# A two-layer attention sandwich on one core: new issue order, the v product as a step of its own, a turned input in half tiles, doubled residual buffers

## The chip, the cores and the metric

The kernel runs on one core of one Trainium2 chip. What counts is the device time of one execution in microseconds (us). The kernel before took 1726.62 us, the median of three runs (1726.5 to 1730.4).

## The reference

The input is 16 batches of 512 rows of 128 numbers. Each batch passes through two sandwiches: a causal linear attention (16 heads of 8) and then two layers of windowed softmax attention (8 heads of 64, windows of 64) with a gated feed-forward net. All of it is float32.

```python
x = x + layernorm(linear_attention(layernorm(x)))
x = x + layernorm(two_layers(layernorm(x)))

def layer(x, ...):
    h = shift_token(x)                  # columns 64..127 of each row come from the row before
    q, k, v = split(h @ wqkv, 3)
    q, k = rotary_xpos(l2norm(q) * qs, l2norm(k) * ksc)
    x = x + local_attention(q, k, v) @ wo
    h = layernorm(shift_token(x)) * lg + lb
    a, g = split(h @ w1 + b1, 2)
    return x + (a * gelu(g)) @ w2 + b2
```

## The kernel before, in words

Everything is cut into **steps**. A step has a kind, a layer, a tile j (0 to 3, a tile is 128 rows of a batch) and a batch n (0 to 15). The kinds of the linear stage are `ln_in, yt, aqkv, at, aq, as, ao, awo` and others, those of the two layers `h, qkv, qkt, s, pt, o, wo, h2t, w1, w2` and others, those of the last stage `ln_out, bring, add_out, store`. Each engine has a list of its steps, written out before the run: `order_of` (L228) adds a start of the stage for each batch (`STARTS`, L105) to a time of the step (`TIMES`, L111) and sorts. These numbers only sort. An engine issues its steps in this order and none overtakes another; semaphores carry the dependences. So steps of up to five batches are mixed: while batch n is in its linear stage, n-1 is in layer 0, n-2 and n-3 are in layer 1, and n-4 in the last stage.

TensorE writes its products into eight banks of PSUM. `banks_of` (L243) walks TensorE's list and gives each product the bank that comes free first by its tables: the time of the step that has it plus `HOLD` (L198). In the run, `take` (L611) makes TensorE wait until the last user's reader has released the bank (`RELEASED`, L452). Since TensorE's list is in order, a bank that is released late stops all that TensorE has behind it.

What the change touches, step by step:

- `h` (TensorE L712): four transposes of 128x128 turn the layer's input `x_res` into one bank. ScalarE's `h` (L923) copies it to `h_cols` as float16, VectorE's `lower_h` (L1156) subtracts to get the low half. The token shift is done here, so each is split in two operations: partitions 0 to 63 as they are, partitions 64 to 127 one column to the right.
- `qkv` (L723): for each tile three products q, k, v, each of three passes into its own bank. q's and k's banks are released by VectorE's `rotate` (L1189), v's by ScalarE's `values` (L947), which stands at another place in ScalarE's list. v then goes by DMA (`v_up`, `v_down`) to `v_even`, which `mix` (step `o`) waits for.
- `at` (L645) and `aq` (L662): `at` takes a bank for the denominator, the state and the turned k; `aq` later turns q into the same bank. ScalarE's `aq` (L912) copies both turned tiles out, and only this releases the bank.
- `y_cols` holds the turned input of the linear stage and then its output; ScalarE's `yt` (L865) waits until GpSimd's `add_mid` (L1347) of the batch before has read it.
- `x_res`, `x_att` are one buffer for a layer, `h2_cols` and `hidden` one for both layers; `add_attention` (L1224) waits for the batch before's `w2`.
- `add_out` (GpSimd L1352): four operations, one for a tile, normalize `x_fin`; a fifth adds `x_back`.

Of the kernel before, what the change touches and what calls it, by code (L numbers as in the profile page):

```python
# [8 lines left out]
B, T, D = 16, 512, 128  # L9
P = 128  # L10
# [81 lines left out]
class Step:  # L92
# [8 lines left out]
    def name(self):  # L101
# [4 lines left out]
    "linear": [-8186, 93342, 194240, 294699, 395525, 496035, 596866, 697868, 798705, 899492, 1000049, 1101185, 1202146, 1302847, 1403762, 1504353],  # L106
    0: [-7501, 93175, 193569, 294364, 394844, 495865, 596872, 697482, 798296, 899009, 1000045, 1101040, 1201770, 1302572, 1403137, 1504259],
    1: [-7646, 93092, 193718, 294379, 395328, 496121, 596906, 697583, 798524, 899499, 1000324, 1101257, 1201825, 1302475, 1402995, 1503262],
    "out": [-13924, 88401, 189642, 289871, 391588, 492444, 592962, 692067, 794240, 895240, 996277, 1099115, 1194579, 1293989, 1427163, 1532813],
# [3 lines left out]
        "yt": [[11620]],  # L113
        "aqkv": [[30918, 34300, 35888, 46174]],
        "at": [[40893, 54980, 69537, 70106]],
        "aq": [[48277, 59369, 76545, 78672]],
        "as": [[60693, 64584, 82321, 85210]],
        "ao": [[62916, 70218, 87299, 92579]],
        "awo": [[95730]],
        "h": [[136220], [260254]],  # L120
        "qkv": [[141293, 141708, 150980, 155470], [265604, 270461, 276927, 288606]],
        "qkt": [[146554, 154814, 155605, 164217], [276700, 284485, 289430, 304718]],
# [7 lines left out]
    },  # L130
    "vector": {
        "ln_in": [[-7606]],
        "arope": [[22387, 25633, 30276, 43580]],
        "phi": [[27370, 32777, 69753, 75760]],
        "den": [[35383, 69194, 85902, 88532]],
        "mask": [[79757, 81548, 101211, 104399]],
        "ln_attn": [[111913]],
        "norm_attn": [[114208]],
        "ln_mid": [[116980]],
        "h": [[127486], [278620]],  # L140
        "ss": [[132451, 140757, 145021, 163722], [284767, 287480, 295065, 309842]],
        "norms": [[133197, 143058, 147499, 175379], [285964, 294347, 303987, 311425]],
        "rope": [[133185, 142728, 146495, 167156], [284902, 291041, 302637, 310517]],
        "max": [[146248, 165263, 172528, 184621], [303949, 313172, 317934, 328119]],
        "rden": [[154783, 170497, 181417, 189125], [308458, 314428, 323320, 332308]],
        "wo": [[178707, 185159, 197051, 204679], [325243, 332370, 341387, 350868]],
        "ln_ffn": [[212779], [382439]],
        "h2t": [[226828], [387181]],
        "gate": [[236485, 240356, 241996], [393466, 393546, 394875]],
        "w2": [[258622], [423183]],  # L150
        "ln_out": [[434343]],
    },
    "scalar": {
        "norm_in": [[12101]],
        "yt": [[20783]],
        "av": [[24918, 28722, 33974, 42247]],
        "phi": [[29853, 35522, 49309, 51041]],
        "slots": [[49756, 50253, 80155, 80842]],
        "aq": [[45764, 56520, 97359, 100197]],
        "ao": [[61032, 81451, 112531, 113960]],  # L160
        "norm_mid": [[127053]],
        "h": [[129993], [257914]],
        "sq": [[135237, 138560, 144668, 148403], [267178, 279296, 294180, 312173]],
        "v": [[136011, 138137, 158782, 161835], [267301, 282034, 318671, 337603]],
        "guess": [[137218, 140754, 147430, 153627], [277102, 284138, 304829, 313796]],
        "qkt": [[142791, 147666, 154519, 162546], [295044, 309695, 312759, 319622]],
        "exps": [[147493, 154717, 159583, 179351], [310962, 316688, 325793, 335317]],
        "pt": [[155204, 159339, 170964, 188533], [315065, 321169, 329524, 340480]],
        "o": [[158308, 161010, 182841, 203921], [319473, 328195, 337583, 347201]],
        "norm_ffn": [[218534], [370628]],  # L170
        "h2t": [[225830], [377882]],
        "gelu": [[238377, 239496, 240556], [385161, 386575, 388205]],
    },
    "gpsimd": {
        "r_in": [[649]],
        "ar": [[28363, 29672, 34235, 46464]],
        "aden": [[35067, 53185, 81569, 90043]],
        "expand": [[52391, 67022, 100237, 101962]],
        "r_attn": [[115592]],
        "add_mid": [[125560]],  # L180
# [1274 lines left out]
```

## Time and profile before

| | |
|---|---|
| median of the runs | 1726.62 us |
| the profiled execution | 1727.47 us, its span 1725.3 us |
| TensorE matmul busy | 1473.8 us, 85% |
| ScalarE busy | 1366.6 us, 79% |
| VectorE busy | 1343.9 us, 78% |
| GpSimd busy | 1183.8 us, 69% |
| TensorE's granted clock, mean | 0.97 |
| chain that ended last | PE 38%, DVE 22%, ACT 19%, issue 11%, POOL 8% |

PE is TensorE, DVE VectorE, ACT ScalarE, POOL GpSimd, PEld TensorE's weight loads, SP the DMA queue's engine. Busy time is the union of an engine's instructions. The chain that ended last is followed back from the last instruction, at each step to what released it; when it moves through all engines, none of them alone sets the time.

### The profile page before, as it was taken

The numbers are of one execution on the slowest core, as the hardware profiler recorded it, in microseconds if no ns is written. First come the engines' busy times: TensorE is split into PE (matmuls) and PEld (weight loads), VectorE is DVE, ScalarE is ACT, GpSimd is POOL, SyncE is SP. The second block draws the span as 40 slices with busy tenths as digits, with TensorE's granted clock in tenths as the row PEclk, the third lists the DMA queues.
The fourth block names the chain that finished last, engine by engine and source line by source line (L and its number), as shares of the span: only waits on it lengthen the run. The fifth ranks groups of instructions, "written<-read, shape, count | busy, mean of one in ns | idle before, by whom it ended". The sixth has DMA issues, their size and how long they took to land.

```text
span 1725.3 us, 60692 instructions
## 1 busy us (share of the span) xinstructions
PE 1473.8 (85%) x23132; PEld 1063.4 (62%) x23132; DVE 1343.9 (78%) x3798; ACT 1366.6 (79%) x4375; POOL 1183.8 (69%) x1238
## 2 busy tenths in 40 slices
PE   4687889898989989889998988998998989898773
PEld 3364666666666666666666666666666666665552
DVE  4667878788888878798887888888787888877552
ACT  3366788887979888797988889798988879788671
POOL 2365767678686767877676787867677786768363
PEclk8699999999999999999999999999999999999996
DMA  3001011021111112110111112011111211111201
GB/s 118 23 15 29 21 27 42 21 57 27 41 27 27 48 33 51 27 48 21 26 48 36 48 27 50 22 31 41 36 48 27 57 27 35 23 30 44 48 17 37
DMA packets 93247, 62.97 MB, mean 36 GB/s; under 512 B 42868, under 2 KB 77856, under 8 KB 92960
## 3 DMA queue, kind: packets, MB, share of 16 engines
q1 hardware_dynamic: 92960, 59.09, 14.1%
q8 instruction: 187, 3.06, 0.8%
q14 instruction: 100, 0.82, 0.2%
HBM read 12.92 MB, written 8.39 MB: 12 GB/s over the span
## 4 chain that ended last, share of the span: by engine, by line
PE 38%; DVE 22%; ACT 19%; issue 11%; POOL 8%; DMA 1%; SPq 1%; POOLq 0%; ACTq 0%; DVEq 0%
ACT probs L977 7%; PE bank L731 6%; PE bank L840 3%; DVE s_low L1213 3%; PE bank L796 3%; PE bank L698 3%; PE bank L745 3%; PE bank L765 3%; DVE qk_sum L1171 2%; DVE qk_tmp L1201 2%; DVE qk_rows L1197 2%; PE bank L807 2%; POOL probs L1405 2%; DVE qk_step L1182 2%; PE bank L677 2%
## 5 line engine op out<-in xcount | busy, mean ns | idle before, releaser
L1392 POOL TENSOR_TENSOR qk_rows<-qk_rows,qk_tmp 128x512 f32<-128x512 f32 x256 | 325.7, 1272 | 113.6 <-DVE qk_tmp L1201 113.5
L977 ACT ACTIVATE probs<-bank,s_low 128x128 f32<-128x128 f32 x1024 | 360.7, 390 | 13.6 <-DVE s_low L1213 13.2
L1405 POOL TENSOR_TENSOR probs<-probs,s_rden 128x512 f32<-128x512 f32 x256 | 261.3, 1042 | 138.3 <-DVE s_rden L1222 138.0
L1395 POOL TENSOR_TENSOR qk_rows<-qk_rows,qk_rnorm 128x512 f32<-128x512 f32 x256 | 268.7, 1050 | 100.8 <-DVE qk_rnorm L1186 90.7
L731 PE MATMUL bank<-wqkv_sb,h_cols 128*128 128x512 f16 x1152 | 275.7, 386 | 22.4 <-ACT probs L977 10.6
L977 ACT ACTIVATION_READ_ACCUMULATOR probs<-bank,s_low 128x1 f32 x1024 | 235.7, 230 | 0.0
L863 ACT ACTIVATE qk_cols<-bank 128x512 f32<-128x512 f32 x256 | 138.9, 596 | 82.7 <-PE bank L745 81.1
L731 PEld LDWEIGHTS bank<-wqkv_sb,h_cols 128*128 128x128 f16 x1152 | 105.3, 99 | 157.4 <-issue 32.8
L1213 DVE TENSOR_REDUCE s_low<-bank 128x4 f32<-128x512 f32 x256 | 164.1, 683 | 37.3 <-PE bank L765 37.2
L1171 DVE TENSOR_REDUCE qk_sum<-qk_rows 128x16 f32<-128x1024 f32 x128 | 155.3, 1213 | 35.5 <-ACT qk_rows L935 34.5
L1201 DVE TENSOR_TENSOR qk_tmp<-bank,rope 128x512 f32<-128x512 f32 x256 | 174.5, 681 | 1.1 <-POOL qk_rows L1392 1.1
L863 ACT ACTIVATE probs_t<-bank 128x512 f32<-128x512 f32 x256 | 138.9, 595 | 45.2 <-PE bank L779 44.8
L1197 DVE TENSOR_TENSOR qk_rows<-bank,rope 128x512 f32<-128x512 f32 x256 | 173.7, 678 | 0.0
L807 PE MATMUL bank<-wo_sb,o_cols 128*128 128x128 f32 x1024 | 147.5, 288 | 14.1 <-ACT v_rows L955 10.1
L935 ACT ACTIVATE qk_rows<-bank 128x512 f32<-128x512 f32 x256 | 144.7, 611 | 12.9 <-PE bank L731 11.1
L807 PEld LDWEIGHTS bank<-wo_sb,o_cols 128*128 128x128 f32 x1024 | 130.1, 196 | 36.3 <-ACT v_rows L955 18.7
L796 PE MATMUL bank<-probs_t,v_even 128*64 128x64 f32 x2048 | 133.4, 229 | 11.1 <-DMA v_even<-v_rows 5.2
L1151 DVE TENSOR_TENSOR room<-bank,const 128x256 f32<-128x256 f32 x256 | 90.8, 418 | 60.4 <-PE bank L677 60.3
L828 PE MATMUL bank<-h_cols,w_sb 128*128 128x512 f16 (+1 forms) x576 | 136.1, 386 | 1.6 <-ACT h_cols L863 0.7
L765 PE MATMUL bank<-qk_cols 64*64 64x128 f32 x4096 | 134.8, 270 | 0.0
L796 PE MATMUL bank<-probs_t,v_rows 128*64 128x64 f32 x2048 | 128.2, 223 | 0.0
L765 PEld LDWEIGHTS bank<-qk_cols 64*64 64x64 f32 x4096 | 122.0, 134 | 8.9 <-issue 0.2
(154 smaller groups left out, 3381.4 us busy)
## 6 DMA issues: line engine op xcount, KB each, us to landing
v_even<-v_rows SPq DMA_DIRECT2D x224, 128.0 KB, 2.3
x_in<-in_L_attn_x SPq DMA_DIRECT2D x16, 256.0 KB, 3.0
kept_rows<-x_in SPq DMA_DIRECT2D x16, 256.0 KB, 3.2
h_rows<-x_att SPq DMA_DIRECT2D x32, 128.0 KB
x_back<-kept_rows SPq DMA_DIRECT2D x16, 256.0 KB, 3.2
out<-x_back SPq DMA_DIRECT2D x16, 256.0 KB, 2.7
h_rows<-x_att SPq DMA_DIRECT2D x32, 112.0 KB
hidden<-in_L_ffn_wqkv SPq DMA_DIRECT2D x1, 768.0 KB
```

What stands on the lines that cost most here:

```text
L731: mm = pe.matmul(to[:, :], h_cols[st.l][:, x_half, st.j * P:(st.j + 1) * P], wqkv_sb[:, st.l, w_half, w * INNER:(w + 1) * INNER], start=(n ...
L765: mm = pe.matmul(to[half][w * WIN:(w + 1) * WIN, c * P:(c + 1) * P], qk_cols[st.l][rows, c, q_at + w * WIN:q_at + (w + 1) * WIN], qk_cols[ ...
L796: mm = pe.matmul(to[half * DH:(half + 1) * DH, c * P + w * WIN:c * P + (w + 1) * WIN], values[l][:, a, head * DH:(head + 1) * DH], probs_t ...
L807: mm = pe.matmul(to[:, 0:D], o_cols[st.l][:, c * P:(c + 1) * P], wo_sb[:, st.l, c, :], start=(c == 0), stop=(c == PAIRS - 1))
L863: return act.activation(to, of, ACT.Copy)
L977: act.activation(probs[st.l][:, a, n, :], bank[b[half]][:, c * P:(c + 1) * P], ACT.Exp, bias=s_low[st.l][:, a, n:n + 1], accum_out=s_sum[s ...
L1197: dve.tensor_tensor(heads64(qk_rows[l][:, a, w, :]), heads64(of), cos.unsqueeze(1).to_broadcast([P, HEADS, DH]), ALU.mult).then_inc(dve_ro ...
L1201: dve.tensor_tensor(qk_tmp[l][:, w, :].rearrange("p (h t c) -> p h t c", t=2, c=DH // 2), of.rearrange("p (h t c) -> p h t c", t=2, c=DH / ...
L1213: dve.tensor_reduce(s_low[st.l][:, a, half * PAIRS:(half + 1) * PAIRS], pair_of(bank[b[half]][:, :]), AX.X, ALU.max, negate=True).then_inc ...
L1392: pool.tensor_tensor(rows(w), rows(w), qk_tmp[l][:, w, :], ALU.add).then_inc(pool_qk.of(st), 1)
L1395: pool.tensor_tensor(heads64(rows(w)), heads64(rows(w)), qk_rnorm[l][:, a, w * HEADS:(w + 1) * HEADS].unsqueeze(2).to_broadcast([P, HEADS, ...
L1405: pool.tensor_tensor(probs[l][:, a, mine, :], probs[l][:, a, mine, :], s_rden[l][:, a, mine].unsqueeze(2).to_broadcast([P, PAIRS, P]), ALU ...
```

## The change

- All of `STARTS` and `TIMES` is new, so the order of every engine is, though the stages overlap in the same way. All of `HOLD` is 0: a product now takes the bank whose last use began longest ago.
- `v` is a step of its own on TensorE with one bank; `qkv` takes two.
- The turned k moves from `at` to `aq`, where both transposes go into a bank of `aq`'s own. `at`'s bank is released by VectorE's second operation of `den` (L1136), `aq`'s by ScalarE's copy.
- `h` makes the shifted layout itself: for each tile one transpose of 128x64 and one product of 128x64 with the identity that lands one column later in partitions 64 to 127, and two small products at the ends. ScalarE and VectorE then need one operation of 128x512 each in place of two.
- `y_cols`, `x_att` and layer 1's input (`x_second`) get two buffers by batch, `h2_cols` and `hidden` one for each layer; the waits on them go one batch further back.
- `add_out` normalizes with two operations of 128x512 with broadcast operands in place of four of 128x128.
- Two clears of `h_cols` at the start are gone, one of `hidden` is added, and the DMA scratch of the build is set to 1024.

```diff
-    "linear": [-8186, 93342, 194240, 294699, ...
+    "linear": [-15426, 85468, 189088, 288471, ...
...
-        x_res = per_layer("x_res", [P, NT, D])
-        x_att = per_layer("x_att", [P, NT, D])
+        x_first = sb("x_first", [P, NT, D])
+        x_second = sb("x_second", [P, 2, NT, D])
+        x_att = per_layer("x_att", [P, 2, NT, D])
...
-            "yt": [(act_yt, 1)], "aqkv": [(dve_arope, 2)], "at": [(act_at, 1)],
+            "yt": [(act_yt, 1)], "aqkv": [(dve_arope, 2)], "at": [(dve_aden, 2)], "aq": [(act_at, 1)],
-            "h": [(dve_h, 2)], "qkv": [(dve_rope, 4), (dve_rope, 2), (act_v, 1)],
+            "h": [(dve_h, 1)], "qkv": [(dve_rope, 4), (dve_rope, 2)], "v": [(act_v, 1)],
...
                 def aq(st, banks):
-                    to = bank[banks_by_name["at", 0, st.j, st.n][0]]
+                    to = take(banks, 0)
                     pe.wait_ge(*pool_aq.at(st))
-                    pe.transpose(to[:, P:2 * P], la_phi[:, st.j, 0:D], ident).then_inc(pe_aq.of(st), 1)
+                    pe.transpose(to[:, 0:P], la_phi[:, st.j, 0:D], ident)
+                    pe.transpose(to[:, P:2 * P], la_phi[:, st.j, D:2 * D], ident).then_inc(pe_aq.of(st), 1)
...
                 def h(st, banks):
+                    rows = x_res(st.l, st.n)
+                    pe.matmul(to[DH:P, 0:2], rows[:, 0, DH:D], qk_cols[st.l][:, 0, 0:2], ...)
                     for j in range(NT):
-                        mm = pe.transpose(to[:, j * P:(j + 1) * P], x_res[st.l][:, j, :], ident)
+                        n = P if j < NT - 1 else P - 2
+                        pe.transpose(to[0:DH, j * P:(j + 1) * P], rows[:, j, 0:DH], ident)
+                        pe.matmul(to[DH:P, j * P + 1:j * P + 1 + n], rows[:, j, DH:D], ident[:, 0:n], ...)
+                    mm = pe.matmul(to[DH:P, T - 2:T], rows[:, NT - 1, DH:D], ident[:, P - 3:P - 1], ...)
...
+                def v(st, banks):
+                    pe.wait_ge(*act_h.at(st))
+                    pe.wait_ge(*dve_h.at(st))
+                    product(st, 2, take(banks, 0)).then_inc(pe_v.of(st), 1)
...
-                    act.wait_ge(*pool_xmid.at(st, back=1))
-                    copy(y_cols[:, :], bank[b[0]][:, :]).then_inc(act_yt.of(st), 1)
+                    act.wait_ge(*pool_xmid.at(st, back=2))
+                    copy(y_cols[:, st.n % 2, :], bank[b[0]][:, :]).then_inc(act_yt.of(st), 1)
...
-                    copy(to[0:DH, 0, :], bank[b[0]][0:DH, :]).then_inc(act_h.of(st), 1)
-                    copy(to[DH:P, 0, 1:T], bank[b[0]][DH:P, 0:T - 1]).then_inc(act_h.of(st), 1)
+                    copy(h_cols[st.l][:, 0, :], bank[b[0]][:, :]).then_inc(act_h.of(st), 1)
...
-                    dve.wait_ge(*dve_w2.at(st, back=1))
+                    dve.wait_ge(*dve_w2.at(st, back=2))
...
-                    for j in range(NT):
-                        pool.tensor_scalar(x_fin[:, j, :], x_fin[:, j, :], ln_mv["out"][0][:, j, 0:1],
-                                           ln_rstd["out"][0][:, j:j + 1], ALU.subtract, ALU.mult).then_inc(pool_fin.of(st), 1)
+                    spread = lambda of: of.to_broadcast([P, NT, D])
+                    pool.tensor_tensor(x_fin[:, :, :], x_fin[:, :, :], spread(ln_mv["out"][0][:, :, 0:1]),
+                                       ALU.subtract).then_inc(pool_fin.of(st), 1)
+                    pool.wait_ge(*pool_fin.at(st, 1))
+                    pool.tensor_tensor(x_fin[:, :, :], x_fin[:, :, :], spread(ln_rstd["out"][0][:, :].unsqueeze(2)),
+                                       ALU.mult).then_inc(pool_fin.of(st), 1)
```

Around the changed steps, the new tensor list of the steady stretch reads `v0.0(-1) wo1.2(-3) at.0(0) o1.3(-3) qkt0.0(-1) qkv0.2(-1) aq.0(0) wo1.3(-3) aqkv.3(0) h1.0(-2) s0.0(-1) qkt0.1(-1) at.1(0) s0.1(-1)`, the kind with its layer, the tile and, in brackets, how many batches behind.

## Rows read from the trace of the kernel before

**Rows 1.** The page: busy time, forty slices of the span, shares of the last chain.
```profile
PE 1473.8 (85%) x23132; PEld 1063.4 (62%) x23132; DVE 1343.9 (78%) x3798; ACT 1366.6 (79%) x4375; POOL 1183.8 (69%) x1238
PE   4687889898989989889998988998998989898773
PEclk8699999999999999999999999999999999999996
...
PE 38%; DVE 22%; ACT 19%; issue 11%; POOL 8%; DMA 1%; SPq 1%; POOLq 0%; ACTq 0%; DVEq 0%
```
**Rows 2.** Busy time of each engine (instructions), clock, DMA share, GB/s, by stretches.
```profile
0.00:100.00 100.00, 58.73 (x606) 37.61 (x606) 55.62 (x197) 37.57 (x109) 36.10 (x58) 0.76 0.21 61
1600.00:1700.00 100.00, 67.80 (x884) 49.15 (x884) 45.91 (x131) 59.96 (x188) 45.06 (x45) 0.87 0.14 33
...
701.80:1396.80 695.00, 627.75 (x10111) 456.28 (x10110) 583.25 (x1639) 593.96 (x1912) 515.02 (x532) 1.00 0.15 37
```
**Rows 3.** Timeline of VectorE: start, length, what; the first step of batches 8 and 15.
```profile
701.83 0.87 DVE L1055 BATCH_NORM_STATS2 ln_stats_in<-x_in 128x6 f32<-128x128 f32 x4
...
1396.84 0.86 DVE L1055 BATCH_NORM_STATS2 ln_stats_in<-x_in 128x6 f32<-128x128 f32 x4
```
**Rows 4.** TensorE's waits, 700 to 1400 us: in total, times, longest.
```profile
PE bank L677 <- POOL room L1374: 10.7, 7, 1.6
PE bank L779 <- ACT qk_cols L863: 8.6, 7, 1.2
PE bank L816 <- ACT y_cols L863: 8.0, 7, 1.1
PE bank L677 <- DVE h_cols L1162: 7.5, 7, 1.1
PE bank L731 <- ACT probs L977: 6.5, 7, 1.1
PE bank L807 <- ACT v_rows L955: 5.4, 14, 0.8
PE bank L649 <- ACT qk_cols L863: 5.2, 7, 0.7
```
**Rows 5.** Timeline: layer 1's products and v's copy, tile 3 of batch 6, tile 0 of 7.
```profile
811.47 1.92 PE L731 MATMUL bank<-wqkv_sb,h_cols 128*128 128x512 f16 x8
...
843.63 0.62 ACT L955 ACTIVATE v_rows<-bank 128x512 f32<-128x512 f32 x1
...
879.48 2.12 PE L731 MATMUL bank<-wqkv_sb,h_cols 128*128 128x512 f16 x9
...
881.63 0.60 ACT L955 ACTIVATE v_rows<-bank 128x512 f32<-128x512 f32 x1
```
**Rows 6.** Timeline: `at`, the state's read, `aq` and its copy, one tile.
```profile
888.49 0.61 PE L658 MATMUL bank<-la_v,la_phi 128*128 128x128 f32 x4
...
891.40 0.42 DVE L1136 TENSOR_TENSOR la_state<-bank,const 128x256 f32<-128x256 f32 x1
...
900.93 0.27 PE L666 MATMUL bank<-const,la_phi 128*128 128x128 f32 x1
...
901.93 0.40 ACT L863 ACTIVATE la_qk_cols<-bank 128x256 f32<-128x256 f32 x1
```
**Rows 7.** Groups by form: copies, subtractions and GpSimd's operations; busy, mean ns, idle before.
```profile
L863 ACT ACTIVATE h_cols<-bank 64x512 f16<-64x512 f32 x32 | 18.9, 589 | 6.9 <-PE bank L720 6.9
L863 ACT ACTIVATE h_cols<-bank 64x511 f16<-64x511 f32 x32 | 18.9, 592 | 0.8
L863 ACT ACTIVATE h_cols<-bank 128x512 f16<-128x512 f32 x32 | 20.1, 628 | 4.9 <-PE bank L816 4.7
L1160 DVE TENSOR_TENSOR h_cols<-bank,h_cols 64x512 f16<-64x512 f32 x32 | 21.7, 677 | 8.4 <-ACT h_cols L863 8.4
L1162 DVE TENSOR_TENSOR h_cols<-bank,h_cols 64x511 f16<-64x511 f32 x32 | 22.2, 694 | 1.0
L1232 DVE TENSOR_TENSOR h_cols<-bank,h_cols 128x512 f16<-128x512 f32 x32 | 21.9, 684 | 4.9 <-ACT h_cols L863 4.9
L1355 POOL TENSOR_SCALAR x_fin<-x_fin,ln_mv_out,ln_rstd_out 128x128 f32<-128x128 f32 x64 | 50.2, 797 | 0.1
L1395 POOL TENSOR_TENSOR qk_rows<-qk_rows,qk_rnorm 128x512 f32<-128x512 f32 x256 | 268.7, 1050 | 100.8 <-DVE qk_rnorm L1186 90.7
```
**Rows 8.** The chain that ended last, TensorE's pieces: start, length, instructions.
```profile
918.55 0.79 PE bank L698 x53
919.34 1.09 PE bank L708 x8
920.43 1.08 PE bank L796 x32
921.51 2.88 PE bank L840 x24
...
984.50 0.44 PE bank L816 x4
984.93 1.94 PE bank L731 x9
```
**Rows 9.** Timeline: layer 0's scores of tile 1, batch 8, and their readers.
```profile
863.98 1.04 PE L765 MATMUL bank<-qk_cols 64*64 64x128 f32 x32
...
865.30 1.28 DVE L1213 TENSOR_REDUCE s_low<-bank 128x4 f32<-128x512 f32 x2
...
867.17 0.37 ACT L977 ACTIVATE probs<-bank,s_low 128x128 f32<-128x128 f32 x1
...
869.82 0.26 ACT L977 ACTIVATION_READ_ACCUMULATOR probs<-bank,s_low 128x1 f32 x1
```
**Rows 10.** The chain that ended last, two pieces of the last 140 us.
```profile
1596.66 4.16 DMA v_even<-v_rows
...
1683.67 3.79 DMA v_even<-v_rows
```
**Rows 11.** Timeline of the last microseconds.
```profile
1718.11 3.14 POOL L1355 TENSOR_SCALAR x_fin<-x_fin,ln_mv_out,ln_rstd_out 128x128 f32<-128x128 f32 x4
1721.33 1.26 POOL L1359 TENSOR_TENSOR x_back<-x_fin,x_back 128x512 f32<-128x512 f32 x1
1722.62 0.38 SPq L540 DMA_DIRECT2D out<-x_back  x1
```
**Rows 12.** DMA issues of the page: kB each, median us to landing.
```profile
v_even<-v_rows SPq DMA_DIRECT2D x224, 128.0 KB, 2.3
```

More of the change, by code:

```diff
@@ L143 @@
[L143 to L150, printed above, removed]
@@ L152 @@
+        "ln_out": [[269019]],
     },
     "scalar": {
[L154 to L163, printed above, removed]
@@ L493, in build @@
         LOADS = [1 + 1 + 1 + 1 + 1 + 1 + 6 + 2 + 2 + (1 if l == 0 else 0) for l in range(DEPTH)]
-        ZEROED = 18
-        READY = [2 + 4 * NT + (4 if l == 0 else 0) for l in range(DEPTH)]
+        ZEROED = 16
+        READY = [3 + 4 * NT + (3 if l == 0 else 0) for l in range(DEPTH)]
         BIASES_WITH = ("aqkv", 0, NT - 1, 1)
@@ L507, in build @@
         pair_of = lambda t: t.rearrange("p (c n) -> p c n", c=PAIRS)
-        turns = [st for _, st in order["tensor"] if st.kind == "h2t"]
-        turn_at = {(st.l, st.n): at for at, st in enumerate(turns)}
-        def ffn_turns(st):
-            at = turn_at[st.l, st.n]
-            return [(before.l, before.n) for before in turns[max(at - 1, 0):at]]
         with nc.Block() as block:
@@ new lines, in h, with product @@
+                    mm = pe.matmul(to[DH:P, T - 2:T], rows[:, NT - 1, DH:D], ident[:, P - 3:P - 1], start=True, stop=True,
+                                   skip_group_check=True)
+                    mm.then_inc(pe_h.of(st), 1)
+                def product(st, w, to):
+                    for n, (x_half, w_half) in enumerate(PASSES):
+                        if x_half == 1 and w == 0:
+                            pe.wait_ge(*dve_h.at(st))
+                        mm = pe.matmul(to[:, :], h_cols[st.l][:, x_half, st.j * P:(st.j + 1) * P],
+                                       wqkv_sb[:, st.l, w_half, w * INNER:(w + 1) * INNER],
+                                       start=(n == 0), stop=(n == 2))
+                    return mm
@@ L723, in qkv @@
                 def qkv(st, banks):
                     pe.wait_ge(*act_h.at(st))
-                    for w in range(3):
-                        to = take(banks, w)
-                        for n, (x_half, w_half) in enumerate(PASSES):
-                            if x_half == 1 and w == 0:
-                                pe.wait_ge(*dve_h.at(st))
-                            mm = pe.matmul(to[:, :], h_cols[st.l][:, x_half, st.j * P:(st.j + 1) * P],
-                                           wqkv_sb[:, st.l, w_half, w * INNER:(w + 1) * INNER],
-                                           start=(n == 0), stop=(n == 2))
-                        mm.then_inc(pe_qkv.of(st), 1)
+                    for w in range(2):
+                        product(st, w, take(banks, w)).then_inc(pe_qkv.of(st), 1)
@@ L914, in aq @@
                     act.wait_ge(*pe_ao.at(st, back=2))
-                    copy(la_qk_cols[:, st.j % 2, :], bank[b[0]][:, P:3 * P]).then_inc(act_at.of(st), 1)
+                    copy(la_qk_cols[:, st.j % 2, :], bank[b[0]][:, 0:2 * P]).then_inc(act_at.of(st), 1)
                 def out_linear(st, b):
@@ L995, in h2t @@
                     act.wait_ge(*pe_h2t.at(st))
-                    for l, n in ffn_turns(st):
-                        turn = Step("w1", l, 2, n)
-                        act.wait_ge(*pe_w1.at(turn))
-                    copy(h2_cols[:, 0, :], bank[b[0]][:, :]).then_inc(act_h2t.of(st), 1)
+                    act.wait_ge(*pe_w1.at(st.of("w1", 2), back=3))
+                    copy(h2_cols[st.l][:, 0, :], bank[b[0]][:, :]).then_inc(act_h2t.of(st), 1)
                 def gelu(st, b):
@@ L1006, in gelu @@
                     act.wait_ge(*pe_w1.at(st, 1))
-                    for l, m in ffn_turns(st):
-                        turn = Step("w2", l, 0, m)
-                        act.wait_ge(*pe_w2.at(turn))
-                    act.activation(hidden[0:n, c, :], bank[b[0]][0:n, :], ACT.Gelu, scale=1 / W_SCALE,
+                    act.wait_ge(*pe_w2.at(st, back=1))
+                    act.activation(hidden[st.l][0:n, c, :], bank[b[0]][0:n, :], ACT.Gelu, scale=1 / W_SCALE,
                                    bias=b1_cols[0:n, st.l, 1, c:c + 1]).then_inc(act_gelu.of(st), 1)
```

235 lines of the change are left out of this document (129 added, 106 removed), and 26 rows, old and new, of tables (HOLD, TIMES).

## The prediction, made before the changed kernel was run

> **What bounds the kernel now.** I read the page first, for busy shares and slices [rows 1], then busy time by stretches [rows 2], the start of two batches [rows 3], TensorE's waits [rows 4], and single steps on the timeline. The kernel fills for some 200 us, then repeats one pattern per batch, then drains [rows 1, 2]. From batch 8 to 15 VectorE's first step moves from 701.83 to 1396.84 us, 7 batches, so **99.3 us a batch** [rows 3]. In those 695 us TensorE is busy 627.75, ScalarE 593.96, VectorE 583.25, GpSimd 515.02, at full clock [rows 2]: 89.7, 84.9, 83.3 and 73.6 us a batch. TensorE is fullest, and yet idle 9.6 us a batch. Its waits say for what [rows 4]. A wait names the engine that came last. Where that engine's tile is not an operand of the waiting product, it was the reader of the bank that the product wants. Six rows are of that kind: L779 (turned probabilities) behind the copy of turned q and k, L816 behind the copy to `y_cols`, L677 behind the subtraction of `h`, L731 behind the exponentials, L807 behind v's copy, L649 behind the copy of q and k. They sum to 41.2 us in 7 batches, **5.9 us a batch of waits for banks**. One row is an operand (L677 behind GpSimd's expansion, 10.7 us, 1.5 a batch). The other 2.2 us are small pieces.
>
> Why banks are short: I paired the k-th product with the k-th read of its bank, from first instruction to last read, over batches 4 to 11. q holds its bank 8.5 us and k little less (64 steps), scores 7.4 (64, second half), v 14.0 (64), `at` 11.4 (32), a turned tile 2.3. Summed over all 140 uses a batch this is 661 us, of the 8 x 99.3 = 794 that the banks have: 6.7 of 8 are taken on average. The worst v waits 32.8 us from product to end of copy [rows 5]. In `at`, the state is read 3.4 us after the start of the step, but the bank is held 14 us until the turned q is copied [rows 6].
>
> **The change, part by part.** The sum is made against the profiled execution, 1727.47 us with a span of 1725.3; the median is 0.9 us below it.
>
> *v as a step of its own, k in `aq`'s bank, HOLD 0.* No product is added. A v that is made when it is wanted can be read as fast as the quickest of today, which take 2.8 us from the start of all three products [rows 5]; with a queue on ScalarE I take 3.5 for 14.0, which frees 84 bank-us a batch. `at` falls to the 3.4 of its state and `aq` adds about 2, some 24 less. So 661 becomes about 553, 5.6 banks of 8. Against that, the bank of longest ago comes back after 8 uses, of now 144 a batch: 8 x 99.3 / 144 = 5.5 us on average, the same for short and long users. For a turned tile (read after 2.3 us) that is more than it needs, for scores and for q and k it is less. What is won is between 0 and the whole 5.9 us a batch. I take half, **-2.95 us a batch**, since the short users make up most of the six rows by what they wait for (copies of q and k, `y_cols`, `h`), but the long ones stay.
>
> *y_cols doubled.* It is in those 5.9: the bank that L816 waits for is released by a copy that waits for GpSimd's add, 1.1 us a batch [rows 4]. Doubling the residuals, `h2_cols` and `hidden` takes away waits that show in none of the rows of TensorE; their cover is the order, which put each writer behind its reader. Nothing, and with the new order never a loss.
>
> *h on TensorE.* Today 4 transposes of 128x128, 0.44 us as in the like step of L816 [rows 8]. After: 4 transposes of 128x64 and 6 float32 products. A float32 product shows as two instructions (8 in 1.09 us for the 4 of L708, 0.136 each), so 16 in all. No row has a 64-wide product that moves 128 columns. Bounds: the 64-wide ones of L796, 32 in 1.08 us or 0.034 each [rows 8], give 0.54; the full ones of L708 give 16 x 0.136 = 2.2. Taken: 12 at 0.10 and the four tiny ones at 0.034, 1.3 us, between the two since the width is that of one and the moved columns are those of the other. So +0.9 a step, **+1.8 us a batch**, from +0.2 to +3.5. I count it in full, as TensorE is the fullest engine.
>
> *h on ScalarE and VectorE.* From 589 + 592 to 628 ns and from 677 + 694 to 684 ns, 32 times [rows 7]: (18.9 + 18.9 - 20.1)/16 = 1.1 and (21.7 + 22.2 - 21.9)/16 = 1.4 us less a batch. Both lie beside TensorE most of the time. The chain that ended last runs 19% on ScalarE and 22% on VectorE [rows 1], so I count those shares: 0.2 + 0.3 = **-0.5 us a batch**.
>
> *Output rows.* Four of 797 ns become two of about 1050, the broadcast product of L1395 [rows 7]: 1.0 us a batch less on GpSimd, which is busy 74% and not the bound. Nothing, except at the very end, where the four are the path [rows 11]: -1.0 once.
>
> *The new order* keeps the stages' overlap. TensorE's list puts `v` late, for v of tile 1 in layer 0 eight steps ahead of its `o`, 6.7 us of products by the lengths of these steps in the trace. In the drain these steps are thin, and there v's transfer already ends two waits, 4.16 and 3.79 us long [rows 10]; v is now later in both. I take +3 us once. The three `h` on the path of fill and drain save one copy and one subtraction each and pay the turn: 3 x (0.9 - 0.59 - 0.69) = -1. The queue of SP gets the same transfers; the bound on its new order is that of the `v` rival below.
>
> **Sum.** -2.95 + 1.8 - 0.5 = -1.65 us a batch, times the 15 starts after the first: -25. The ends: -1 + 3 - 1 = +1. 1727.5 - 25 + 1 = 1703.5, at the median **1703 us**.
>
> By itself stands what the Trainium skill says in TensorEngine Tiling (Array Packing), Restrictions: column tiling disables transpose mode for float32 input. By that the four half transposes of `h` would be ordinary float32 products, and the turn would cost near the upper bound; that result is the second rival. No row of before has such a transpose, so nothing here speaks for it or against it.
>
> **Rivals.**
> 1. *The banks free TensorE wholly.* All 5.9 us go: -5.9 + 1.8 - 0.5 = -4.6 a batch, -69, 1658 us. For it: 108 bank-us freed. Against: TensorE would be busy 91.5 of 94.7 us, and the others 88% and more, in lists that can't overtake.
> 2. *The half tiles cost as full float32 products.* +3.5 in place of +1.8: -2.95 + 3.5 - 0.5 = 0, 1728 us, no change. For it: the moved columns are as many as at L708. Against: narrow tiles of L796 overlap in pairs at a quarter of the price.
> 3. *Slower: the ring of banks.* With HOLD 0 the scores' second bank is asked for 5.5 us after it was taken. Today it is held 7.4: the example goes from the start of the product at 863.98 to the last exponential's end at 870.08, 6.1 us [rows 9]. If ScalarE and VectorE are no quicker, TensorE waits 8 x 1.9 = 15 us a batch there, and with the operand waits of 1.5 is idle 16.7 instead of 9.6. With h that is +9 a batch at worst; a wait gives time to all banks held at the time, so I take a third, +3, 45 in all: 1772 us. It decides from the point where TensorE's idle time passes 9.6 - 1.8 + 0.5 = 8.3 us a batch, which is a mean hold of 6.3 us. Against: the shortest possible hold is 1.04 + 1.28 + 2.9 = 5.2, product, maxima and eight exponentials [rows 9].
> 4. *v comes too late.* Product 0.6, copy 0.6, issue and transfer about 3 [rows 12] are 4.2 us, and ScalarE's queue adds. Two `o` steps a batch that wait 1.2 us each would cost 2.4, and -1.65 becomes +0.75: 1739 us. Against: 6.7 us of products between.
>
> **How the numbers follow.** Forecast 0.42, wholly freed banks 0.20, dear half tiles 0.13, ring of banks 0.15, late v 0.10. A measurement of this kernel tells about 0.3%, 5 us, from no change. Faster: 0.42 + 0.20 + 0.03 of the second rival (where the banks give more than half) + 0.03 of the fourth = 0.68. Same: 0.07 + 0.03 = 0.10. Slower: 0.03 + 0.15 + 0.04 = 0.22. The forecast's own range is 1688 to 1718, a third of a us per batch either way for h and two thirds for the banks. The range goes up to 1755, which leaves out half of the ring, and down to 1662, which leaves out half of the first rival.
>
> **What would show it.** A batch of 97.6 us between first steps from batch 8 to 15; TensorE's busy time up by 1 to 3 us a batch; the six bank rows near half of 41 us, and new rows that name exponentials or the rotation's `qk_tmp` where the third rival holds; `h` on the chain of about 1.3 us, 2.2 for the second rival; v's copy within 4 us of its product; waits of L796 for `v_even` in the steady part for the fourth. I am wrong if the batch stays at 99.3 us although the bank waits are gone: then order and hand-overs between engines set the pace, not the banks.

## The result, and the profile after

The changed kernel takes **1708.7 us**, the median of three runs (1708.49 to 1709.25), against 1726.62 before: the ratio is 0.9896, with a 95% interval from 0.9872 to 0.9919. That is faster, by 17.9 us, inside the range and 5.7 us above the forecast of 1703. The page of its profiled execution (1708.7 us, span 1706.9), with the lines that answer to [rows 1]:

```profile
PE 1517.4 (89%) x23516; PEld 1088.1 (64%) x23516; DVE 1280.2 (75%) x3767; ACT 1332.1 (78%) x4343; POOL 1161.5 (68%) x1204
...
PE   3678899999989999999999999999999899998864
...
PEclk9789999999999999999999999999999999999987
...
PE 58%; ACT 17%; DVE 10%; issue 9%; POOL 4%; SPq 1%; DMA 1%; ACTq 0%; POOLq 0%; DVEq 0%
```

TensorE's share of the last chain goes from 38% to 58%, VectorE's from 22% to 10%: the kernel is now bound more by one engine and less by hand-overs. But the slices show that this doesn't begin at once: the first three are emptier than in [rows 1] (3, 6, 7 for 4, 6, 8). Next the first step of batches 8 and 15 on VectorE's timeline, which answers to [rows 3]:

```profile
701.12 0.87 DVE L1069 BATCH_NORM_STATS2 ln_stats_in<-x_in 128x6 f32<-128x128 f32 x4
...
1378.14 0.86 DVE L1069 BATCH_NORM_STATS2 ln_stats_in<-x_in 128x6 f32<-128x128 f32 x4
```

Seven batches take 677.0 us, **96.7 us a batch** in place of 99.3. Batch 8 starts at the same time as before, although each batch is 2.6 us shorter. The starts of the other batches say why. From the first start to the fourth it is 194.0 us before and 208.2 after, **14.2 us lost in the fill**. The twelve that follow take 1192.5 and 1160.1 us, **32.4 us won**. From the last start to the end it is 328.5 and 328.8, no difference. With a first start 0.5 us earlier these make up the 18.4 us by which the spans differ. Busy time by stretches, the columns as in [rows 2]:

```profile
0.00:100.00 100.00, 51.07 (x474) 31.30 (x475) 45.79 (x169) 28.32 (x76) 27.66 (x47) 0.85 0.19 55
1600.00:1700.00 100.00, 68.30 (x775) 45.68 (x772) 41.08 (x113) 52.70 (x144) 38.88 (x38) 0.88 0.12 30
701.10:1378.10 677.00, 642.01 (x10278) 465.42 (x10277) 553.41 (x1625) 577.62 (x1899) 505.79 (x519) 1.00 0.16 38
```

A batch now has 91.7 us of TensorE (89.7 before), 82.5 of ScalarE (84.9), 79.1 of VectorE (83.3) and 72.3 of GpSimd (73.6). TensorE's idle time fell from 9.6 to 5.0 us. TensorE's waits from 700 to 1400 us, in total, times and longest, answer to [rows 4]:

```profile
PE bank L797 <- issue: 7.7, 8, 1.2
PE bank L763 <- POOL qk_rows L1408: 5.6, 7, 1.0
PE bank L678 <- DVE room L1165: 4.9, 8, 0.7
PE bank L814 <- ACT probs_t L881: 3.8, 7, 0.6
PE bank L737 <- DVE qk_tmp L1212: 3.7, 7, 0.5
PE bank L678 <- issue: 2.8, 7, 0.5
PE bank L678 <- DVE hidden L1253: 2.7, 7, 0.6
```

The six bank rows of before are gone. What waits for a reader that is not an operand is L678 behind `room` and behind `hidden`, and L737 behind `qk_tmp`: 11.3 us, 1.6 a batch in place of 5.9. The 5.9 is too low, for by the same rule one more row of before belongs to it (L745 turns q and k, and `qk_tmp` is not its operand):

```profile
PE bank L745 <- DVE qk_tmp L1201: 4.5, 7, 1.0
```

With it the kernel before waits 6.5 us a batch for banks. The two rows of `issue` in the changed kernel, 10.5 us, are idle time for which the profile shows no cause. The steps that the change touches, grouped by form (busy, mean ns, idle before), answer to [rows 7]:

```profile
L726 PE MATMUL bank<-const,x_first 128*64 128x128 f32 x96 | 21.6, 307 | 0.0
L725 PE MATMUL bank<-const,x_first 128*64 128x128 f32 x64 | 19.6, 307 | 0.0
L881 ACT ACTIVATE h_cols<-bank 128x512 f16<-128x512 f32 x64 | 38.3, 598 | 66.6 <-PE bank L728 61.5 <-PE bank L834 5.1
L1174 DVE TENSOR_TENSOR h_cols<-bank,h_cols 128x512 f16<-128x512 f32 x32 | 22.0, 688 | 30.4 <-ACT h_cols L881 30.3
L1365 POOL TENSOR_TENSOR x_fin<-x_fin,ln_mv_out 128x512 f32<-128x512 f32 x16 | 16.7, 1044 | 0.2
```

ScalarE, VectorE and GpSimd got what was counted: one operation of 598 ns, one of 688, two of about 1042. The half transposes (L725) are 64 in a layer, 4 a step: one instruction each, as the whole ones of before. And `h` on TensorE's timeline, layer 0 of batch 8:

```profile
741.43 0.23 PE L721 MATMUL bank<-qk_cols,x_first 128*64 128x2 f32 x2
741.59 0.30 PE L725 MATMUL bank<-const,x_first 128*64 128x128 f32 x1
741.82 0.43 PE L726 MATMUL bank<-const,x_first 128*64 128x128 f32 x2
742.18 0.30 PE L725 MATMUL bank<-const,x_first 128*64 128x128 f32 x1
```

From start to start a transpose takes 0.23 us and a product 0.36, the pair 0.59, against 0.11 for a whole transpose of 128x128 (four in 0.44, [rows 8]). Between 300 and 1400 us, from its first instruction to that of the next step, `h` takes **2.59 us** in layer 0 and **2.64** in layer 1. In the kernel before it was 0.44 to 0.88 us, waits for the next step included, with a median of 0.74.

### The profile page after: what moved, and what is told of

It reads as the page before. It is cut to its first block, busy times and chain, and to the rows that moved or that the text cites. A ratio compares the mean times of both kernels' runs of the same rounds, so it can differ in the third digit from the quotient of the medians.

```text
span 1706.9 us, 61593 instructions
## 1 busy us (share of the span) xinstructions
PE 1517.4 (89%) x23516; PEld 1088.1 (64%) x23516; DVE 1280.2 (75%) x3767; ACT 1332.1 (78%) x4343; POOL 1161.5 (68%) x1204
## 4 chain that ended last, share of the span: by engine, by line
PE 58%; ACT 17%; DVE 10%; issue 9%; POOL 4%; SPq 1%; DMA 1%; ACTq 0%; POOLq 0%; DVEq 0%
ACT probs L995 7%; PE bank L737 6%; PE bank L814 6%; PE bank L783 6%; PE bank L825 5%; PE bank L846 4%; PE bank L699 3%; PE bank L858 3%; PE bank L726 3%; PE bank L797 3%; PE bank L678 3%; ACT qk_rows L953 2%; PE bank L777 2%; PE bank L763 2%; PE bank L642 2%
## 5 line engine op out<-in xcount | busy, mean ns | idle before, releaser
L737 PE MATMUL bank<-wqkv_sb,h_cols 128*128 128x512 f16 x1152 | 292.4, 385 | 10.9 <-DVE qk_tmp L1212 7.3
L995 ACT ACTIVATION_READ_ACCUMULATOR probs<-bank,s_low 128x1 f32 x1024 | 241.2, 236 | 0.0
L737 PEld LDWEIGHTS bank<-wqkv_sb,h_cols 128*128 128x128 f16 x1152 | 98.7, 98 | 136.1 <-issue 45.1
L953 ACT ACTIVATE qk_rows<-bank 128x512 f32<-128x512 f32 x256 | 148.4, 604 | 38.0 <-PE bank L737 37.5
L825 PE MATMUL bank<-wo_sb,o_cols 128*128 128x128 f32 x1024 | 141.0, 281 | 4.8 <-ACT o_cols L881 3.1
L846 PE MATMUL bank<-h_cols,w_sb 128*128 128x512 f16 (+1 forms) x576 | 141.4, 392 | 2.2 <-ACT h_cols L881 1.4
L814 PEld LDWEIGHTS bank<-probs_t,v_even 128*64 128x64 f32 x2048 | 106.1, 138 | 38.2 <-issue 33.9
```

The source lines that it names most:

```text
L737: mm = pe.matmul(to[:, :], h_cols[st.l][:, x_half, st.j * P:(st.j + 1) * P], wqkv_sb[:, st.l, w_half, w * INNER:(w + 1) * INNER], start=(n ...
L814: mm = pe.matmul(to[half * DH:(half + 1) * DH, c * P + w * WIN:c * P + (w + 1) * WIN], values[l][:, a, head * DH:(head + 1) * DH], probs_t ...
L825: mm = pe.matmul(to[:, 0:D], o_cols[st.l][:, c * P:(c + 1) * P], wo_sb[:, st.l, c, :], start=(c == 0), stop=(c == PAIRS - 1))
L846: mm = pe.matmul(to[0:n, :], w1_sb[:, st.l, w_half, half * HID + at_:half * HID + at_ + n], h2_cols[st.l][:, x_half, :], start=(p == 0), s ...
L953: act.activation(qk_rows[st.l][:, st.j % 2, w, :], bank[b[w]][:, :], ACT.Square).then_inc(act_sq.of(st), 1)
L995: act.activation(probs[st.l][:, a, n, :], bank[b[half]][:, c * P:(c + 1) * P], ACT.Exp, bias=s_low[st.l][:, a, n:n + 1], accum_out=s_sum[s ...
```

## The experiments

Each was measured beside fresh runs of the kernel before (medians 1725.4 to 1729.8), and its ratio refers to these. "Period" is the distance of the starts of batches 8 and 15, over 7.

**1. The half tiles alone, taken out and put in.** In `after_h_whole` the new kernel turns `h` whole; in `before_h_tiles` the old one turns it in halves. ScalarE's and VectorE's operations of `h` change with it, two where `h` is whole and one where it is in halves.

```diff
-    pe.matmul(to[DH:P, 0:2], rows[:, 0, DH:D], ...)
     for j in range(NT):
-        pe.transpose(to[0:DH, j * P:(j + 1) * P], rows[:, j, 0:DH], ident)
-        pe.matmul(to[DH:P, j * P + 1:j * P + 1 + n], rows[:, j, DH:D], ident[:, 0:n], ...)
-    mm = pe.matmul(to[DH:P, T - 2:T], ...)
+        mm = pe.transpose(to[:, j * P:(j + 1) * P], rows[:, j, :], ident)
...
```

> The kernel after, with the old h: four transposes of 128x128, two copies and two subtractions. In the trace of after a batch takes 96.7 us and an h step holds TensorE 2.64 us, against 0.83 before. Theory A, TensorE sets the pace (95% busy in the steady part): 3.6 us a batch less on TensorE, 1.1 more on ScalarE, 1.4 more on VectorE; batch 94 to 95 us, about 1680 us. Theory B, the new order and the hand-overs between engines set the pace: the longer h on ScalarE and VectorE shows instead, batch 96.7 to 98 us, 1709 to 1730 us.

> The kernel before, with the new h alone. Theory A: TensorE, 90% busy, gets 3.6 us a batch more, and pays at least half of it: batch 101 to 103 us, 1750 to 1780 us. Theory B: its 9.6 us of idle time a batch swallow it and the shorter copies help: batch 98.5 to 99.5 us, 1715 to 1730 us.

Measured: `after_h_whole` 1698.97 us, ratio 0.9844 (0.9814 to 0.9875), period 95.97; `before_h_tiles` 1758.36 us, ratio 1.0184 (1.0155 to 1.0213), period 101.3. Their steady stretches, seven batches each, first of `after_h_whole`, then of `before_h_tiles`:

```profile
693.70:1365.50 671.80, 620.54 (x10110) 451.03 (x10108) 562.60 (x1639) 588.92 (x1912) 506.09 (x519) 0.99 0.16 38
```

```profile
717.30:1426.40 709.10, 658.78 (x10278) 473.75 (x10278) 572.31 (x1625) 583.74 (x1898) 514.62 (x532) 0.99 0.15 36
```

In the new order half tiles add 3.1 us of TensorE a batch (91.7 against 88.6), take 1.6 off ScalarE and 1.3 off VectorE, and cost 0.75 us of time. In the old order they add 4.4 us of TensorE (94.1 against 89.7) and cost 2.0. In both kernels this part of the change, as it is issued here, loses: 10 us in one, 32 in the other. Everything else together gains 3.3 us a batch (99.3 to 96.0).

**2. v as a step of its own, alone in the old order.**

```diff
+    "v": [[141294, 141709, 160700, 163500], [265605, 270462, 304000, 341000]],
...
+    "v": [[[0], [0], [8000], [8000]], [[0], [0], [10000], [10000]]],
...
-    for w in range(3):
+    for w in range(2):
...
+    def v(st, banks):
+        product(st, 2, take(banks, 0)).then_inc(pe_v.of(st), 1)
```

> The kernel before, with v as a step of its own, put late for tiles 2 and 3 of both layers, order of all other steps as before (banks are dealt anew by the same rule). v holds its bank some 8 us there in place of 17 to 33. Theory A, scarce banks are what TensorE waits for: some of the 5.9 us of bank waits go, batch 96.5 to 98.5 us, 1685 to 1715 us. Theory C, the new order as a whole made the gain and v's bank alone does nothing: 1722 to 1732 us.

Measured: 1821.95 us, ratio 1.0561 (1.0528 to 1.0594), period 105.6. v's bank is held 2.7 us on average over batches 4 to 11, from the first instruction of v's own product to the end of its copy, where it was 12.7 before. That did not free TensorE. The product moved, but ScalarE's list stayed as it was. Among ScalarE's waits in this run from 700 to 1400 us:

```profile
ACT probs_t L875 <- PE bank L791: 37.2, 27, 4.0
ACT v_rows L967 <- PE bank L731: 18.1, 8, 2.6
```

It stands 37.2 us for turned probabilities (16.3 before) and 18.1 for v itself, with all that follows in its list. The second wait, 2.6 us a batch at tile 2 of layer 1, is not there in the kernel before: the new place of v's product is too late for the old place of its copy. So the run shows that v can't be moved alone in the old lists. What a shorter hold would be worth by itself, with the copy moved too, it doesn't show.

**3. One bank less, and two banks held longer.** `after_7banks` deals the new order seven banks. `v_early` puts two of the eight v products of a batch back behind their q and k while ScalarE copies them where it did. It is to be compared with `after_banks_from_start` (below), on which it is built.

```diff
-            b = min(set(range(BANKS)) - set(banks[step.name()]), ...)
+            b = min(set(range(BANKS - 1)) - set(banks[step.name()]), ...)
```

```diff
-        "v": [[6373, 27000, 30446, 37758], [123178, 170608, 180539, 190515]],
+        "v": [[-3761, 27000, 30446, 37758], [123178, 132440, 180539, 190515]],
...
-    "v": [[[0], [0], [0], [0]], [[0], [0], [0], [0]]],
+    "v": [[[18135], [0], [0], [0]], [[0], [46169], [0], [0]]],
```

> The kernel after, with seven of the eight banks dealt out. A bank then comes back after 7 uses, 4.7 us in place of 5.4. Theory A, the freed banks carry the new order: scores (held 7 us) and q, k (8 us) are asked for too early, batch over 101 us, 1780 us or more. Theory C, banks are plenty after the change: batch 97 to 98 us, 1710 to 1730 us.

> The kernel with the banks dealt from the start; on TensorE v of tile 0 in layer 0 and of tile 1 in layer 1 stand right behind their q and k, as in the old kernel, while ScalarE copies them where it did, so these two banks are held some 10 and 38 us longer in each batch (the dealing leaves them out for 18 and 46 us). No operation is added. Theory (time goes by how many banks are in the ring): some 50 to 64 bank-us of 774 a batch are gone; a whole bank less cost 168 us, so 50 to 110 us slower. Rival (v's place matters only through its own product's wait): within 5 us of after_banks_from_start.

Measured: `after_7banks` 1877.16 us, ratio 1.0875 (1.0846 to 1.0904), period 108.1. `v_early` 1821.81 us, ratio 1.0533 (1.05 to 1.0566), period 105.3; the kernel that it is built on took 1699.02, so +122.8 us, a little over the upper end of the expectation. TensorE's longest waits, first of `after_7banks`, then of `v_early`:

```profile
PE bank L858 <- DVE qk_tmp L1212: 17.6, 6, 2.9
PE bank L737 <- ACT probs L995: 14.0, 21, 0.9
```

```profile
PE bank L858 <- DVE qk_tmp L1212: 20.5, 7, 2.9
PE bank L797 <- ACT probs L995: 6.4, 6, 1.2
```

The same row leads both: `w2` behind the rotation, a bank that VectorE still reads. v's own bank is named only in `after_7banks`, in a lesser row (L642 behind v's copy, 4.1 us). How long the banks are held does decide, with all eight needed; `v_early` also deals later products other banks, and the run does not part the two.

**4. The other parts of the bank scheme, undone one at a time in the new order.** `after_at_held` turns k in `at`'s bank again, held until ScalarE's copy. `after_hold` deals the banks of q, k and the scores with a hold instead of by last start. `after_waits_back_one` uses two buffers of `y_cols` and `x_att` as if they were one.

```diff
-            "at": [(dve_aden, 2)], "aq": [(act_at, 1)],
+            "at": [(act_at, 1)],
...
-    "at": [[[0], [0], [0], [0]]],
+    "at": [[[9000], [12000], [7000], [13000]]],
```

```diff
-    "qkv": [[[0, 0], ...      "s": [[[0, 0], ...
+    "qkv": [[[3000, 2000], ...      "s": [[[0, 2000], ...
```

```diff
-                    act.wait_ge(*pool_xmid.at(st, back=2))
+                    act.wait_ge(*pool_xmid.at(st, back=1))
...
-                    dve.wait_ge(*dve_w2.at(st, back=2))
+                    dve.wait_ge(*dve_w2.at(st, back=1))
```

> The kernel after, with the turned k back in at's bank: it is held until ScalarE's copy of the turned q, the banks are dealt with a hold of 7 to 13 us for it, the order is the same. Theory A, banks carry the gain: 4 x 8 us of bank time more a batch, TensorE waits for banks 1 to 3 us a batch more, 1725 to 1755 us. Theory C, this part alone is too small to show: 1704 to 1714 us.

> The kernel after, same order, with the banks dealt with a hold of 3 and 2 us more for q and k and of 2 us more for the second bank of the scores, so that the long users are asked for later and the short ones sooner. Ring theory (my third rival): TensorE's waits for the banks of scores and q, k shrink, 1695 to 1705 us. Rival: after the change the banks left waits of 1.5 us a batch only, and their dealing moves them about, 1705 to 1725 us.

> The kernel after with its doubled buffers, but yt waits for the batch before's add_mid and add_attention for the batch before's w2, as with one buffer of y_cols and of x_att. Theory: the doubled buffers are worth 1 us a batch where the old kernel waited for y_cols, so 1720 to 1730 us. Rival: the new order has put the readers first anyway, 1706 to 1711 us.

Measured: `after_at_held` 1780.28 us, ratio 1.0327 (1.0303 to 1.0351), period 102.6; `after_hold` 1775.11 us, ratio 1.0298 (1.0266 to 1.0329), period 101.2; `after_waits_back_one` 1758.52 us, ratio 1.0199 (1.0175 to 1.0223), period 100.3. The leading wait of TensorE in each, in this order:

```profile
PE bank L857 <- DVE qk_tmp L1211: 19.0, 7, 2.7
```

```profile
PE bank L797 <- ACT qk_cols L881: 20.2, 7, 3.0
```

```profile
PE bank L642 <- ACT y_cols L881: 18.6, 7, 2.7
```

Each is one wait of up to 2.7 to 3.0 us, once a batch, and accounts for 2.7 to 2.9 of the 3.6 to 5.8 us that the batch gets longer. The third is that of doubled `y_cols`. In the prediction only its bank wait stood in the sum (1.1 us a batch), and the other doubled buffers were priced at nothing. In the new order ScalarE would reach `y_cols` before GpSimd has read it, and does so in each batch. In the second the theory of the ring fell: giving the long users a longer hold was meant to help and costs 66 us.

**5. Where the fill loses.** In `after_first_linear` batch 0's linear stage is sorted by the old table, on every engine.

```diff
-                    placed.append((t + start, len(placed), Step(kind, l, j, n)))
+                    due = FIRST[engine][kind][j] if n < 1 and kind in FIRST.get(engine, ()) else t
+                    placed.append((due + start, len(placed), Step(kind, l, j, n)))
```

> The kernel after, but the linear stage of batch 0 alone sorted by the old table (shifted to the same start); all later batches as they are. In the traces batch 0 reaches its first ln_attn at 57.3 us before and 70.0 after, and this distance stays to the end. Theory D, the new order within the linear stage is written for the steady part and costs 13 us where nothing else fills the engines: batch 0 near 57 to 60 us, about 1695 to 1700 us. Rival: the late start is made up or lost again in the fill of the next batches, 1706 to 1711 us.

Measured: 1710.07 us, ratio 0.9914 (0.9887 to 0.994). `ln_attn` of batch 0, at 57.3 us before and 70.0 after, comes at 67.0, and nothing is won at the end. So it is not that order. TensorE's timeline of the first products of batch 0 shows the cause, here in the changed kernel:

```profile
17.87 1.62 PE L642 MATMUL bank<-w_la,y_cols 128*128 128x384 f32 x2 [0.78 <-ACT y_cols L881]
20.79 1.65 PE L642 MATMUL bank<-w_la,y_cols 128*128 128x384 f32 x2 [1.31 <-DVE la_tb L1128]
23.75 1.65 PE L642 MATMUL bank<-w_la,y_cols 128*128 128x384 f32 x2 [1.31 <-DVE la_tb L1128]
```

The kernel before issues the first three of these products in one piece:

```profile
18.31 4.21 PE L642 MATMUL bank<-w_la,y_cols 128*128 128x384 f32 x6 [0.69 <-ACT y_cols L863]
```

With seven other banks empty, each of them waits until VectorE has read the one before: it is dealt **the same bank again**. `banks_of` starts all banks as free from 0 (`free, banks = [0] * BANKS, {}`), and TensorE's new list begins at a time of -138058, where the old one began at 3434. A bank once used at a time below 0 counts as free for longer than one that was never used. That lasts for the first 31 steps of TensorE's list; in the old list no step lies below 0. `after_banks_from_start` changes this one line of the changed kernel:

```diff
-    free, banks = [0] * BANKS, {}
+    free, banks = [placed[0][0] - 1] * BANKS, {}
```

> The changed kernel; only the table that deals the banks starts below the first time of the list instead of at 0. In the new tables the first 31 steps of TensorE's list (batch 0's linear stage and the start of batch 1's) have times below 0, so a bank once used there counts as free for longer than one never used, and the same bank is dealt again at once. The trace of the changed kernel shows it: in batch 0 three of the four products of L642 start 1.3 us after VectorE's read of the one before, where the old kernel issues three in one piece. Theory (the 14 us that the first three batches lose are this): ln_attn of batch 0 moves from 70.0 back to about 58 to 62 us, the pace later stays at 96.7 us a batch, time 1695 to 1700 us. Rival (the fill loses by its order or by the pace of the products, whatever the bank): ln_attn stays at 67 to 70 us, 1706 to 1711 us.

Measured: **1699.02 us**, ratio 0.9827 (0.9797 to 0.9857); `ln_attn` of batch 0 at 58.7, the first three batches 197.7 us in place of 208.2, the period 96.6 as it was. The three products are one piece again:

```profile
18.01 4.21 PE L642 MATMUL bank<-w_la,y_cols 128*128 128x384 f32 x6 [0.69 <-ACT y_cols L881]
```

That gives back 10.5 of the 14.2 us that the fill had lost, and 9.7 us of the time. `both_fixed` is this kernel with `h` turned whole, as in experiment 1.

> The kernel of the run before it, and h turned whole (four transposes of 128x128, two copies, two subtractions, as in the old kernel). If the two costs are separate they add up: 10 us less than the run before it, 1685 to 1690 us. If the gain from whole tiles was taken in the same idle time of the fill, it is 1693 to 1700 us.

Measured: 1686.13 us, ratio 0.9756 (0.9729 to 0.9784). The first three batches take 193.6 us, as before the change (194.0), so the other 4 us of the fill were the half tiles. Taken out singly the two costs were 9.7 us each, together 22.6: they add up, and a little more.

**6. Why `h` takes 2.6 us.** `h_halves_apart`, also built on `after_banks_from_start`, issues the same sixteen instructions, the four transposes first.

```diff
     for j in range(NT):
+        pe.transpose(to[0:DH, j * P:(j + 1) * P], rows[:, j, 0:DH], ident)
+    for j in range(NT):
         n = P if j < NT - 1 else P - 2
-        pe.transpose(to[0:DH, j * P:(j + 1) * P], rows[:, j, 0:DH], ident)
         pe.matmul(to[DH:P, j * P + 1:j * P + 1 + n], rows[:, j, DH:D], ident[:, 0:n], ...)
```

> The kernel with the banks dealt from the start; in h on TensorE the four transposes of 128x64 stand together ahead of the products, instead of a transpose and a product alternating between the two column halves of the array. Same instructions, same number. Theory (the pair costs 0.60 us since each instruction moves to the other column half or between a transpose and a product): the step falls from 2.6 to 1.5 to 2.0 us and the time by 3 to 8 us. Rival (the instructions cost what they cost, in any order): the step stays at 2.5 to 2.7 us, the time within 3 us of after_banks_from_start.

Measured: **1675.93 us**, ratio 0.9688 (0.9658 to 0.9719), 23 us less than 1699.02, far more than expected; period 95.2. The step on TensorE's timeline, and the steady stretch of seven batches:

```profile
724.82 0.23 PE L721 MATMUL bank<-qk_cols,x_first 128*64 128x2 f32 x2
724.98 0.63 PE L724 MATMUL bank<-const,x_first 128*64 128x128 f32 x4
725.53 1.08 PE L727 MATMUL bank<-const,x_first 128*64 128x128 f32 x8
726.45 0.23 PE L729 MATMUL bank<-const,x_first 128*64 128x2 f32 x2
```

```profile
684.50:1351.10 666.60, 632.18 (x10278) 466.09 (x10276) 553.53 (x1625) 578.35 (x1898) 506.42 (x519) 1.00 0.16 38
```

Start to start, the four transposes take 0.55 us and the eight instructions of products 0.92; the step takes 1.80 us in layer 0 and 1.84 in layer 1, where it took 2.59 and 2.64. So 0.8 us were the price of going back and forth, about 0.13 us for each of the six changes saved. With two such steps a batch TensorE has 1.6 us less to do and the batch is 1.4 us shorter: almost one to one. Of all that ran this is the fastest kernel. It also turns the result of experiment 1 round: against `both_fixed`, which has `h` whole, TensorE is busy 1.6 us more a batch (90.3 against 88.7), and yet the batch is 0.8 us shorter and the kernel 10 us faster. The half tiles gain once their instructions stand grouped.

A change goes to the other column half and, at once, from transpose to product or back. Neither by itself has a price in these traces. The products of `o` change column half at each one, and 32 instructions take 1.08 us (L796 in [rows 8]; they move 64 columns and not 128). And at full width the kernel before goes from products to a transpose and back at 0.11 us an instruction:

```profile
888.49 0.61 PE L658 MATMUL bank<-la_v,la_phi 128*128 128x128 f32 x4
888.94 0.27 PE L660 MATMUL bank<-const,la_phi 128*128 128x128 f32 x1
889.05 0.39 PE L649 MATMUL bank<-la_phi,const 128*128 128x128 f32 x2
```

What is left is the two changes together, or one of them in half tiles that move 128 columns. No run tells these apart.

## Why the prediction was right, and where it was not

The direction and the range held, and of the mechanism that TensorE waits less for banks. That the time came within 5.7 us of the forecast is in part luck, because two misses cancel: the steady part gained more than forecast, and the fill, which had no term, lost most of that.

- *The banks, -2.95 us a batch.* The bank waits fell by 4.3 us (5.9 to 1.6), by 4.9 with the row that was left out. Without the half tiles the batch is 3.3 us shorter, near the term. But only 2.3 of the 3.3 are idle time of TensorE (9.6 to about 7.3 in `after_h_whole`), the rest is a busy time of 88.6 in place of 89.7 us, of which the prediction has nothing. v's bank, put at 3.5 us, is held 3.3 us on average over batches 4 to 11 and 5.3 at the longest. Counted in the same way it was 12.7 and 31.6 before: the prediction's 14.0 and 32.8 run from the start of q's product, when v's bank is not yet in use. How the 3.3 us divide between the order and the bank scheme stays open, since each part was tried only with lists made for the other.
- *Doubled buffers, nothing.* As a comparison with the old order nothing in the runs speaks against it. As a price of the part in the new order it fails: with single buffers of `y_cols` and `x_att`, `after_waits_back_one` takes 50 us more, with a wait for `y_cols` of 2.7 us a batch. The new order leans on the doubled `y_cols`; for `x_att` no such wait is seen.
- *h on TensorE, +0.9 us a step, and ScalarE and VectorE, -0.5 us a batch.* Both were mis-sized, in opposite directions. The step takes 2.6 us, not 1.3, and lies above the upper bound of 2.2: the bound counted instructions and not what it costs to alternate. Turned whole in the same order it takes 0.53 to 0.59 us, so it grew by 2 us and not by 0.9. Yet the net price was 0.75 us a batch, where the sum had +1.3. TensorE was busy 3.1 us more a batch for it. If that counts nearly in full, as in experiment 6, the shorter copies and subtractions gave back about 2.4 us a batch, not 0.5. `h_halves_apart` against `both_fixed` gives the same (1.6 us more busy, 0.8 shorter). This is worked out and was not tried by itself. Their share of the last chain was the wrong measure for an operation that the next product waits for.
- *The new order keeps the overlap.* This is **the step that failed**. The prediction priced the order at its end (+3 us for v in the drain) and took the fill as it was. The drain didn't change: 328.5 and 328.8 us, and v's transfer is not on the last chain there. The fill lost 14.2 us, 10.5 of them by a start value of 0 in a planner whose tables begin below 0, and about 4 by the half tiles. The start value and the tables that begin below 0 stood in the code and in the new tables and could have been read ahead of the run.
- *The ends, -1 for the output rows.* The last normalization takes 2.1 us where it took 3.14. Held.

The rivals. *Banks free TensorE wholly*: closer in the waits than thought (4.3 of 5.9), not in time. *Dear half tiles*: its price on TensorE was met and passed, its time, 1728, was not, for the reason above. The Trainium skill, TensorEngine Tiling (Array Packing), Restrictions, says that column tiling disables transpose mode for float32 input. The half transposes here are one instruction each, and where they stand together 0.14 us from start to start, near the 0.11 of a whole one and far from the 0.23 of a product. So the trace shows no price of that rule. The Trainium skill, on the same page under Tiling Modes, Key Properties, states that a change of tiling mode drains the engine, and not a change of tile alone. By that, experiment 6 should have gained nothing if the column half were the cause; it gained 0.8 us a step. That fits the products of `o`, which change column half and show no price. *The ring of banks*: from 700 to 1400 us no wait of the changed kernel names the exponentials; one names the rotation's `qk_tmp` (3.7 us). Experiments 3 and 4 show how near it was: one bank less, or one held longer, brings on waits behind the rotation and, in experiment 3, the exponentials. *v comes too late*: in the steady part no row of TensorE's waits names v's copy or `v_even`. (TensorE's list has nine steps between v of tile 1 in layer 0 and its `o`, where the prediction counted eight.)

What would make me wrong was a batch that stays at 99.3 us although the bank waits are gone. It didn't stay. `before_v_step` is not that case either: v's banks were freed there, but TensorE still waits for others (8.7 us behind `qk_cols`, 6.9 behind `h_cols`), and ScalarE waits for v.

## What to carry to other kernels

Where every engine works through a fixed list, the order, the dealing of banks, the point at which a bank is released and the number of buffers are one design: of this change, which gains 18 us as a whole, single buffers, k's bank held longer or another dealing cost 50 to 72 us when they alone are put back, and a bank less or two held longer 168 and 123. The rows of the old order did not give these prices. When a table of due times is replaced, read what the planner assumes of its first values, and compare the first few batches and not only the steady ones. And on the engine that binds, look at the sequence within a step: the same instructions in another order were worth 23 us.

## What the runs showed of the hardware

Float32 transposes of 128x64 and products of 128x64 that move 128 columns take 0.23 and 0.36 us when they alternate (and with each change go to the other column half), and 0.14 and 0.23 when each kind stands together. At 128x128 a float32 transpose between products takes 0.11 us, as it does among transposes. In the fill, from 0 to 100 us, the granted clock was 0.85 in the changed kernel and 0.76 in the kernel before, with TensorE busy 51.07 and 58.73 us: the stretch with the higher clock did less, so the clock didn't cause the loss there.
